# Attention stage: masked scores kept in SBUF instead of PSUM, and TensorE and ScalarE steps reordered

### What is the reference?

```python
q = _split_heads(query @ wq_k + wq_b, H)      # H = 16, query (4, 1024, 256)
k = _split_heads(key_in @ wk_k + wk_b, H)     # 64 keys for each of the 4 batches
v = _split_heads(value @ wv_k + wv_b, H)
logits = jnp.einsum('bhqd,bhkd->bhqk', q, k) / jnp.sqrt(jnp.asarray(dh, q.dtype))
neg = (1.0 - mask.astype(q.dtype)) * -1000000000.0
logits = logits + neg[:, None, :, :]
attn = jax.nn.softmax(logits, axis=-1)
attn = attn * group_prob[:, None, :, :]
out = jnp.einsum('bhqk,bhkd->bhqd', attn, v)
out = out.transpose(0, 2, 1, 3).reshape(query.shape[0], -1, H * dh)
return out @ wo_k + wo_b
```

### What does the change do?

The scores get one PSUM tensor for each buffer and each half of the heads. VectorE's add writes the masked scores to `probs` in SBUF, in two halves, and the maximum and the subtraction read them there; the wait for `grouped` moves ahead of the add. TensorE's scores wait for the add (`added`), not for the subtraction (`shifted`). TensorE's steps go from project, turn, score, mix to score, turn, project, mix; ScalarE's exps goes ahead of keep_turned.

```diff
@@ -969,8 +969,7 @@
         pT = m.sbuf("pT", [P, 8, P])
         mixedT = [m.sbuf(f"mixedT{i}", [P, KC, P]) for i in range(2)]
         high, total, inv = (([m.sbuf(f"{n}{i}", [P, H]) for i in range(2)]) for n in ("high", "total", "inv"))
-        scores = [m.psum(f"scores{i}", (P, KC, 512)) for i in range(2)]
-        heads_of = [t[:].rearrange("p c (h s) -> p (c h) s", s=S) for t in scores]
+        scores = [[m.psum(f"scores{i}{c}") for c in range(KC)] for i in range(2)]
         turned = [m.psum(f"turned{i}") for i in range(2)]
         mixed, y = m.psum("mixed"), m.psum("y")
         (q_ready, scores_done, added, high_done, shifted, exp_done, total_done, inv_done, grouped, weighted_done,
@@ -981,16 +980,16 @@
         with nc.Block() as block:
             @block.tensor
             def _(pe):
-                nc.tensor.sem_inc(shifted, 2)
+                nc.tensor.sem_inc(added, 2)
                 nc.tensor.sem_inc(pT_done, 2)
                 nc.tensor.sem_inc(mixedT_done, 1)
                 nc.tensor.sem_inc(out_done, 1)
 
                 def score(g, b):
                     pe.wait_ge(q_ready, number(g, b))
-                    pe.wait_ge(shifted, number(g, b))
+                    pe.wait_ge(added, number(g, b))
                     for c in range(KC):
-                        last = nc.tensor.matmul(scores[b % 2][:, c, :], q[b % 2][:, c, :], w["keys"][:, c, b, :, :].rearrange("p h s -> p (h s)"),
+                        last = nc.tensor.matmul(scores[b % 2][c][:], q[b % 2][:, c, :], w["keys"][:, c, b, :, :].rearrange("p h s -> p (h s)"),
                                                 start=True, stop=True)
                     last.then_inc(scores_done, 1)
 
@@ -1022,7 +1021,7 @@
                     for c in range(KC):
                         last = nc.tensor.matmul(y[:, 0:D], mixedT[b % 2][:, c, :], w["wo"][:, c, :], start=c == 0, stop=c == KC - 1)
                     last.then_inc(y_done, 1)
-                in_steps(pe, [(project, 4), (turn, 3), (score, 0), (mix, 3)])
+                in_steps(pe, [(score, 0), (turn, 3), (project, 4), (mix, 3)])
 
             @block.scalar
             def _(act):
@@ -1035,7 +1034,7 @@
                     nc.scalar.activation(q[b % 2][:], q_all[:, :, bass.ds(g * B * P + P * b, P)], ACT.Copy).then_inc(q_ready, 1)
 
                 def exps(g, b):
-                    act.wait_ge(shifted, number(g, b) + 2)
+                    act.wait_ge(shifted, number(g, b))
                     nc.scalar.activation(probs[b % 2][:], probs[b % 2][:], ACT.Exp).then_inc(exp_done, 1)
 
                 def keep_turned(g, b):
@@ -1049,7 +1048,7 @@
                 def keep_mixed(g, b):
                     act.wait_ge(mixed_done, number(g, b) + 1)
                     nc.scalar.activation(mixedT[b % 2][:].rearrange("p c n -> p (c n)"), mixed[:, 0:D], ACT.Copy).then_inc(mixedT_done, 1)
-                in_steps(act, [(fetch, 0), (keep_turned, 3), (exps, 1), (keep_mixed, 3)])
+                in_steps(act, [(fetch, 0), (exps, 1), (keep_turned, 3), (keep_mixed, 3)])
 
             @block.vector
             def _(dve):
@@ -1059,14 +1058,16 @@
                 def shift(g, b):
                     n = number(g, b)
                     s = b % 2
+                    dve.wait_ge(grouped, n)
                     dve.wait_ge(scores_done, n + 2)
-                    nc.vector.tensor_tensor(heads_of[s], heads_of[s], tile_of(w["neg"], g, b).unsqueeze(1).broadcast_to([P, H, S]),
-                                            ALU.add).then_inc(added, 1)
-                    dve.wait_ge(added, n)
-                    nc.vector.tensor_reduce(high[s][:], heads_of[s], AX.X, ALU.max).then_inc(high_done, 1)
-                    dve.wait_ge(grouped, n)
+                    for c in range(KC):
+                        last = nc.vector.tensor_tensor(probs[s][:, 8 * c:8 * c + 8, :], scores[s][c][:].rearrange("p (h s) -> p h s", s=S),
+                                                       tile_of(w["neg"], g, b).unsqueeze(1).broadcast_to([P, 8, S]), ALU.add)
+                    last.then_inc(added, 1)
+                    dve.wait_ge(added, n + 2)
+                    nc.vector.tensor_reduce(high[s][:], probs[s][:], AX.X, ALU.max).then_inc(high_done, 1)
                     dve.wait_ge(high_done, n)
-                    nc.vector.tensor_tensor(probs[s][:], heads_of[s], high[s][:].unsqueeze(2).broadcast_to([P, H, S]),
+                    nc.vector.tensor_tensor(probs[s][:], probs[s][:], high[s][:].unsqueeze(2).broadcast_to([P, H, S]),
                                             ALU.subtract).then_inc(shifted, 1)
 
                 def sums(g, b):
```

### Where does the old version spend its time?

How to read it: one execution, slowest core, us unless ns; L and a number is a source line. 1 busy time by engine, 2 the same in 40 slices (tenths; PEclk the granted TensorE clock), 3 DMA queues, 4 the chain that set the end, 5 groups by cost and what they waited for, 6 DMA issues and landing times. The chain is left out here.

```text
span 8434.3 us, 813385 instructions
## 1 busy us (share of the span) xinstructions
PE 6828.4 (81%) x380504; PEld 5803.5 (69%) x380505; DVE 4235.9 (50%) x21151; ACT 3225.4 (38%) x15030; POOL 279.8 (3%) x289
## 2 busy tenths in 40 slices
PE   6888888888888888888888888888888888776687
PEld 5777777777777777777777777777777777553454
DVE  5555555554554455455555455545545555565712
ACT  3333333333333333333333333333333333332322
POOL 0000000000000000000000000000000000012501
PEclk8999999999999999999999999999999999888798
DMA  2000000000000000000000000000000000000333
GB/s 85 5 0 0 0 0 0 0 0 0 0 0 0 0 0 0 0 0 0 0 0 0 0 0 0 0 0 0 0 0 0 0 0 0 0 6 18 111 116 112
DMA packets 62186, 95.43 MB, mean 11 GB/s; under 512 B 13633, under 2 KB 50497, under 8 KB 60993
## 3 DMA queue, kind: packets, MB, share of 16 engines
q1 hardware_dynamic: 59072, 86.54, 3.0%
q0 software_dynamic: 3072, 8.39, 0.3%
HBM read 74.99 MB, written 19.92 MB: 11 GB/s over the span
## 5 line engine op out<-in xcount | busy, mean ns | idle before, releaser
L304 PE MATMUL scan_sums<-rec_wh,scan_hT 128*4 128x64 f32 x131008 | 2392.1, 219 | 4.2 <-issue 4.1
L425 DVE STREAM_TRANSPOSE scan_sums<-scan_sums 128x64 f32<-128x64 f32 x6144 | 1546.0, 266 | 1137.6 <-PE scan_sums L304 1137.3
L304 PEld LDWEIGHTS scan_sums<-rec_wh,scan_hT 128*4 128x4 f32 x131008 | 1989.5, 89 | 4.9 <-issue 4.9
L304 PE MATMUL scan_sums<-rec_wa,scan_aT 128*4 128x64 f32 (+1 forms) x65536 | 1104.3, 219 | 382.0 <-ACT scan_aT L385 382.0
L304 PEld LDWEIGHTS scan_sums<-rec_wa,scan_aT 128*4 128x4 f32 (+1 forms) x65536 | 915.4, 88 | 570.9 <-ACT scan_aT L385 570.9
L304 PE MATMUL scan_sums<-rec_wx,scan_xT 128*4 128x64 f32 (+1 forms) x65536 | 1292.1, 219 | 7.7 <-issue 6.8
L304 PE MATMUL scan_sums<-rec_wi,scan_hT 128*4 128x64 f32 (+1 forms) x65536 | 1102.5, 219 | 168.8 <-DVE scan_hT L475 165.2
L304 PEld LDWEIGHTS scan_sums<-rec_wi,scan_hT 128*4 128x4 f32 (+1 forms) x65536 | 913.6, 88 | 357.6 <-DVE scan_hT L475 353.9
L304 PEld LDWEIGHTS scan_sums<-rec_wx,scan_xT 128*4 128x4 f32 (+1 forms) x65536 | 1024.2, 89 | 8.4 <-issue 7.4
L365 ACT ACTIVATE scan_sums<-rec_bias 128x192 f32<-128x192 f32 x2050 | 687.2, 335 | 475.1 <-DVE scan_hT L475 469.5
L370 ACT ACTIVATE scan_tanh_f<-scan_sums 128x8 f32<-128x8 f32 x2048 | 364.1, 178 | 1187.9 <-DVE scan_sums L425 1187.9
(11 more groups left out here) (247 smaller groups left out, 5750.5 us busy)
## 6 DMA issues: line engine op xcount, KB each, us to landing
experts_bias<-in_b SPq DMA_DIRECT2D x40, 640.0 KB, 3.8
moe_w<-in_w SPq DMA_DIRECT2D x16, 1024.0 KB, 12.3
slots_x<-route_zero SPq DMA_DIRECT2D x40, 128.0 KB, 1.7
experts_x<-slots_x SPq DMA_DIRECT2D x40, 128.0 KB, 2.1
slots_y<-experts_y SPq DMA_DIRECT2D x40, 128.0 KB, 1.7
w_xres<-in_x_steps SPq DMA_DIRECT2D x8, 512.0 KB, 11.3
w_xres<-in_x SPq DMA_DIRECT2D x4, 1024.0 KB, 11.7
out<-w_xres SPq DMA_DIRECT2D x8, 512.0 KB, 3.0
```

Source lines behind the costliest of these rows:

```text
L304: last = nc.tensor.matmul(sums[layer][BANK[g]][32 * j:32 * j + ROWS[g], 0:64], state[:, k, FIRST[g]:FIRST[g] + ROWS[g]], weight[:, k, j, 6 ...
L425: nc.vector.transpose(turned[l][g], sums[l][g][:, 0:64]).then_inc(gates_turned[l][g], 1)
```

### What were the times without the change?

| | |
|---|---|
| time, median of 3 | 8431.55 us (8430.83 to 8436.1) |
| the profiled execution's own time | 8436.1 us |
| its span, mean granted TensorE clock | 8434.3 us, 0.977 |
| stretch 7800 to 7900 us, inside the attention loop: PE, DVE, ACT, POOL busy | 78.75, 94.56, 49.22, 86.48 us |
| granted clock in that stretch | 1.00 |
| attention, one tile: 8 transposes (L1004), exps (L1039) | 1.09, 1.06 us |
| experts stage, two 128x512 adds with one PSUM input back to back (L1424) | 1.29 us |
| POOL L1098 product that the add at 7845.56 would wait for | 7841.96, 2.37 us |
| POOL L1095, one tile | 0.72 us |

### Did it help?

New time over old: 1.0061, so slower.

The kernel after the change took 8486.05 us (median of 4, 8477.99 to 8488.23) against 8433.47 us before: ratio 1.0061, 95% interval 1.0047 to 1.0077, so about 52 us slower.

What follows compares the result with a forecast made beforehand. The prediction took VectorE to set the pace where the change acts, and summed 8431.55 + 2 (split add) + 62 (subtraction's wait for GpSimd) = 8495 us, the order's cost hidden; range 8434 to 8506 us.

Steps and rivals of the forecast that it cites:

- VectorE sets the pace of the loop: Attention loop: VectorE's six operations follow without a gap, 5.65 us a tile, about 181 us over 32 tiles.
- The add of the mask, split in two halves: VectorE's add as two halves: 1.29 us as a pair against 1.22, about +0.05 us a tile, 1 to 2 us in all.
- The wait for GpSimd's product with group_prob, moved ahead of the add: On VectorE: claimed to cost nothing, since the product it asks for ended at 7844.33, before the add.
- The subtraction and the GpSimd product run one after the other: VectorE's subtraction, both inputs in SBUF, waits 2.0 us for GpSimd's product with group_prob; 30 to 32 tiles, 60 to 65 us.
- The new order of steps: TensorE and ScalarE: later projection alone costs 0 to 0.4 us a tile, up to 13 us; hidden behind the longer wait.
- slack of the projection: TensorE's projection ended at 7846.88, its user started at 7850.87: 4.0 us, which the 4.03 us now ahead just uses.
- The way to the other side: VectorE and GpSimd overlap freely, earlier-released scores trim fill and drain: about 8428 us; free overlap in all 0.3.
- free overlap with the order's cost: VectorE and GpSimd overlap freely but TensorE's order costs time: 8434 to 8446 us; free overlap in all 0.3.

### Why was the prediction right: two SBUF inputs exclude GpSimd?

The main cause of the slowdown is that VectorE's subtraction of the maxima now reads both inputs from SBUF and then does not run while one of GpSimd's operations runs, which here all read SBUF. It took 3.11 us in the median tile instead of 1.22, 86.9 us instead of 39.2 in all; in the first tile, with GpSimd idle, it still took 1.22 us. With the maxima put into PSUM, and the scores released by the subtraction again, it was back at 1.22 us in every tile, and the kernel at 8442.13 us instead of 8486.05.

Point by point:

- VectorE sets the pace of the loop, with no gaps. Right: the loop grew by what VectorE's chain grew, 5.65 to 7.39 us a tile on average. Only 7.6 us of that, over all tiles, were gaps, waits for the projection that the loop did not have before.
- The add of the mask, split in two halves, costs 1 to 2 us in all. Right: 40.9 against 39.2 us. (Its own two lengths, 1.29 and 1.22 us, differ by 0.07 us a tile and not by 0.05.)
- The wait for GpSimd's product with group_prob, moved ahead of the add, costs nothing. Nearly: it held the add up once, for 1.0 us, in the tile in which the GpSimd product had itself been held up (2.35 to 3.33 us).
- The subtraction and the GpSimd product run one after the other, with a wait of 2.0 us. Right in mechanism and, in a settled tile, in size: 3.17 - 1.22 = 1.95 us. The place of the wait follows from the reciprocal, which starts GpSimd's three operations and also VectorE's next four, so that the subtraction comes just after the product has begun. The Trainium skill, "SBUF — State Buffer", section "Who interferes with whom", says that a VectorE instruction with two SBUF inputs contends with a GpSimd instruction that reads SBUF, and that the order of issue decides which one blocks. The traces agree: the subtraction grew by 1.95 us where the product was first, and the product by 0.98 us (2.35 to 3.33) in the one tile where the subtraction went ahead of it.
- The size of that term was taken too large: 2.0 us times 30 to 32 tiles, 60 to 65 us, where the subtraction grew by 47.7 us, 1.5 us in the mean. In the first three tiles GpSimd is not yet in step (waits of 0 to 0.9 us). And where VectorE waited for the projection, 7.6 us in 8 tiles, GpSimd had gone on meanwhile and the subtraction waited that much less. With 6.1 us more of waits for the projection over the whole stage, 1.7 us for the add and smaller terms the stage grew by 54.5 us and the time by 52.6; the forecast was 64.
- The new order of steps uses up the 4.0 us of slack of the projection and is hidden behind the longer wait. Right in the path, and hidden as forecast: taking the new order back from the kernel after changed nothing that can be measured (8484.5 us against 8486.05). The size, up to 13 us for the order alone, is close to the measured 15 us (8442.86 against 8427.85 us, new order on the kernel before) in part by luck. The forecast spread 0 to 0.4 us evenly over the tiles; measured, VectorE waited about 0.37 us in every second settled tile, and 9.8 of the 13.3 us of waits fell in four tiles in which TensorE's granted clock was low and its score matmuls took 3.01 to 3.78 us instead of 1.88. The forecast had no such term. The two causes do not add, since a tile is as long as the later of two chains.
- The way to the other side was free overlap, with a trimmed fill and drain. It did not happen. With the overlap made free by the maxima in PSUM the kernel took 8442 us, inside the 8434 to 8446 us named for free overlap with the order's cost, and the 14.3 us that remained were those of the order.

### What carries over to other kernels?

When VectorE and GpSimd work side by side, count for each VectorE operation how many of its tensor inputs lie in SBUF. One input in PSUM, even one as small as 16 maxima a partition, kept the two engines free of each other here. If two SBUF inputs can't be avoided, place the operation against GpSimd's: moving a 0.73 us GpSimd add behind the product that was waited for gave back 17 to 23 of the 52.6 us lost, by which runs are compared. And look for such a wait in the duration of an instruction, not in the idle time before it.

### What did the runs show of the hardware?

- At the end of a GpSimd instruction the waiting VectorE one went first, although GpSimd's next was already in its queue: with the bias add put behind the product, that add took 1.71 us instead of 0.73, the median over 32 tiles.
- The exclusion is for whole instructions: in the kernel after the change the subtraction ended 1.07 to 1.09 us after the end of the GpSimd one in each of the 31 tiles in which it met one, whatever part of it had been waited for. Its own duration ran from 1.26 to 3.27 us there.
- TensorE's clock in the loop was lower with the longer tile. Its mean granted clock between 7800 and 7900 us was 1.00 before and 0.86 after; in a stretch at 0.58, mostly at the lower level of 1.2 GHz, four score matmuls took 3.78 us, against 1.98 us in the tile before. Just ahead of them TensorE had stood idle for 2.44 us before it mixed the values and 0.79 us before the scores. This made the projection late in some tiles, by 7.6 us in 8 tiles, but cost no time that shows: with the old order of steps put back these waits were gone, and the subtraction took 7.7 us longer instead. Where the two engines overlapped freely, with only the order changed, such slow tiles did cost time, 9.8 us of waits in four of them.
